# A state-space mixer on one core: decayed copies of C, and carried products added up in the diagonal products' bank

## What was changed

The decays `exp(A_cs)` are made once at the opening by ScalarE, written to DRAM and sent back per tile and head as rows to all 128 partitions. Per tile VectorE (head 0) and GpSimd (head 1) multiply them by C. The carried products use these copies, per head, and add to the diagonal products in `psD`. ScalarE's exponential per tile, VectorE's multiplication of the carried products and GpSimd's addition go away. In the tail of a group the projection of B's first half comes ahead of the first output product. The step counts of the semaphores follow.

```diff
+    es_d = nc.dram_tensor("decays_from_chunk_start", [H, T], F32, kind="Internal").ap()
-        E, _ = put("decay_in", [P, NB, NCH, P], F32)
-        ER, _ = put("decay_rows", [P, NB, NCH - 1, P], F32)
+        CE, _ = put("C_decayed", [P, 2, NB, NCH - 1, P], F32)
...
             def decay_rows(t):
                 for h in range(2):
-                    sp.dma_start(ER[h * HP:(h + 1) * HP].rearrange("p b c i -> p b (c i)"),
-                                 cs_d[bass.ds(2 * t + h, 1)].rearrange("a (b c) -> a b c", b=NB)[:, :, P:]
-                                 .to_broadcast([HP, NB, (NCH - 1) * P])).then_inc(e_in, 16)
+                    sp.dma_start(CE[:, h].rearrange("p b c i -> p b (c i)"),
+                                 es_d[bass.ds(2 * t + h, 1)].rearrange("a (b c) -> a b c", b=NB)[:, :, P:]
+                                 .to_broadcast([P, NB, (NCH - 1) * P])).then_inc(e_in[h], 16)
...
+            sp.wait_ge(es_ok, NB)
+            sp.dma_start(es_d, dtS[3][:]).then_inc(es_out, 16)
+            sp.wait_ge(es_out, 16)
             decay_rows(0)
...
+                    sp.wait_ge(t_full["D"][1], BASE["D"][1] + t + 1)
+                    apart(sp)
+                    decay_rows(t + 1)
...
                             mm = pe.matmul(psD[rows, b, c * P:(c + 1) * P], HC[:, b * NCH + c, rows],
-                                           LM[:, h, b, c], start=True, stop=True)
-                    mm.then_inc(t_full["D"][b], 1)
+                                           LM[:, h, b, c], start=(c == 0), stop=False)
+                    mm.then_inc(diag_ok, 1)
+                for h in range(2):
+                    pe.wait_ge(ce_ok[h], t + 1)
                 for b in range(NB):
                     fill("X", b, 2)
                     for c in range(NCH - 1):
-                        k = (b * NCH + c + 1) * P
-                        mm = pe.matmul(psX[:, b, c * P:(c + 1) * P], ST[:, b, c], CT[:, k:k + P],
-                                       start=True, stop=True)
-                    mm.then_inc(t_full["X"][b], 1)
+                        for h in range(2):
+                            rows = slice(h * HP, (h + 1) * HP)
+                            mm = pe.matmul(psD[rows, b, (c + 1) * P:(c + 2) * P], ST[:, b, c, rows],
+                                           CE[:, h, b, c], start=False, stop=(c == NCH - 2))
+                    mm.then_inc(t_full["D"][b], 1)
...
-                share(0, 0)
                 if last:
+                    share(0, 0)
...
                 else:
-                    for b in range(NB):
-                        b_or_c(0, b)
+                    b_or_c(0, 0)
+                    share(0, 0)
+                    b_or_c(0, 1)
                     share(1, 0)
...
-                def decay_in():
-                    act.wait_ge(e_in, 32 * (t + 1))
-                    act.wait_ge(y_step, Y0 + 4 * t - 3)
-                    apart(act)
-                    act.activation(E[:, :, 1:NCH], ER[:], ACT.Exp).then_inc(e_ok, 1)
...
+                    for b in range(NB):
+                        cols = slice(b * S, (b + 1) * S)
+                        act.activation(dtS[3][:, cols], dtS[4][:, cols], ACT.Exp).then_inc(es_ok, 1)
...
-        def state_part(e, t, s):
-            y4 = YG[:, bass.ds(s, 1), :].rearrange("p a (b c i) -> p (a b) c i", b=NB, c=NCH)
-            for b in range(NB):
-                e.wait_ge(t_free["X"][b], BASE["X"][b] + PT["X"][b] * (t + 1))
-                e.wait_ge(t_free["D"][b], BASE["D"][b] + t + 1)
+        def decayed(e, t, h):
+            e.wait_ge(e_in[h], 16 * (t + 1))
             apart(e)
-            e.tensor_tensor(y4[:, :, 1:NCH], y4[:, :, 1:NCH], E[:, :, 1:NCH], ALU.add).then_inc(y_step, 1)
+            ce = CE[:, h].rearrange("p b c i -> p b (c i)")
+            e.tensor_tensor(ce, ce, CT[:].rearrange("p (b c) -> p b c", b=NB)[:, :, P:], ALU.mult).then_inc(ce_ok[h], 1)
...
 # VectorE, in a tile, behind the recurrence over the chunks
+                decayed(dve, t, 0)
                 if not last:
                     lo(raw_h, WTh, wth_hi, t + 3, wth_lo)
...
+                if end:
+                    lo(raw_b, WTbc[:, 0], wtb_hi, 2 * g + 3, wtb_lo)
                 dve.wait_ge(dh_ok, t + 1)
                 for b in range(NB):
                     dve.wait_ge(t_full["D"][b], BASE["D"][b] + t + 1)
                     y = YG[:, bass.ds(s, 1), b * S:(b + 1) * S].rearrange("p a t -> p (a t)")
                     dve.tensor_tensor(y, y, psD[:, b], ALU.add).then_inc(t_free["D"][b], 1)
-                for b in range(NB):
-                    dve.wait_ge(t_full["X"][b], BASE["X"][b] + 3 * t + 3)
-                    dve.wait_ge(e_ok, t + 1)
-                    dve.tensor_tensor(E[:, b, 1:NCH], E[:, b, 1:NCH],
-                                      psX[:, b, 0:(NCH - 1) * P].rearrange("p (c i) -> p c i", c=NCH - 1), ALU.mult
-                                      ).then_inc(t_free["X"][b], 1)
...
 # GpSimd, in a tile
                 if not first:
-                    state_part(pool, t - 1, s - 1)
+                    gated(pool, t - 1, s - 1, False)
...
                 if not first:
-                    gated(pool, t - 1, s - 1, False)
-                if not first:
                     squared(t - 1, s - 1, g)
+                if opening:
+                    pool.wait_ge(bc_ok, 2 * NB)
+                decayed(pool, t, 1)
```

More of the change, by code:

```diff
@@ L196, in macaron @@
         l_full, l_free = family("tail")
-        PT = {"R": (0, 0), "P": (2, 2), "X": (3, 3), "D": (1, 1)}
+        PT = {"R": (0, 0), "P": (2, 2), "X": (2, 2), "D": (1, 1)}
         PL = {"R": (0, 0), "P": (2, 2), "X": (2, 2), "D": (4, 4)}
@@ L224, in macaron @@
         btap_ok = sem("bc_tap_made"); bconv_st = sem("bc_conv_step"); bc_ok = sem("bc_made")
-        dif_ok = sem("causal_rows_made"); e_in = sem("decay_rows_in"); e_ok = sem("decay_in_made"); exp_ok = sem("decay_exp_made")
+        dif_ok = sem("causal_rows_made"); exp_ok = sem("decay_exp_made")
         m_ok = [sem(f"scores_made_head{h}") for h in range(2)]
+        es_ok = sem("decays_from_start_made"); es_out = sem("decays_written")
+        e_in = [sem(f"decay_rows_in_head{h}") for h in range(2)]; ce_ok = [sem(f"C_decayed_head{h}") for h in range(2)]
+        diag_ok = sem("diagonal_products_made")
         xd_ok = sem("hid_dt_decay_made"); st_step = sem("state_step")
@@ L377, in _ @@
             cs_rows(0, 1)
+            sp.wait_ge(wtg_lo, 1)
+            rows(sp, raw_g, 1, rawg_in)
+            sp.wait_ge(t_full["P"][0], BASE["P"][0] + 1)
+            out_rows(0, 0)
+            sp.wait_ge(es_ok, NB)
+            sp.dma_start(es_d, dtS[3][:]).then_inc(es_out, 16)
+            sp.wait_ge(es_out, 16)
             decay_rows(0)
@@ L384, in tile @@
             def tile(t, s, g, first, end, last, opening=False):
[L385 to L391, removed]
+                if not opening:
+                    if first:
+                        sp.wait_ge(t_full["X"][0], BASE["X"][0] + 2 * t + 1)
+                    else:
+                        sp.wait_ge(wo_hi, t)
+                    apart(sp)
+                    out_rows(t, s)
                 if not last:
@@ L396, in tile @@
                         cs_rows(t + 1, h)
[L397 to L402, removed]
+                    if not opening:
+                        sp.wait_ge(wtg_lo, t + 1)
+                        apart(sp)
+                        rows(sp, raw_g, t + 1, rawg_in)
                     sp.wait_ge(wth_lo, t + 3)
@@ L405, in tile @@
                     rows(sp, raw_h, HID0 + t + 3, rawh_in)
+                    sp.wait_ge(t_full["D"][1], BASE["D"][1] + t + 1)
+                    apart(sp)
+                    decay_rows(t + 1)
             def tail(g, last):
                 if last:
-                    sp.wait_ge(t_full["X"][1], BASE["X"][1] + PT["X"][1] * TILES)
-                    sp.wait_ge(e_ok, TILES)
+                    for b in range(NB):
+                        sp.wait_ge(t_full["D"][b], BASE["D"][b] + TILES)
                     load_down(sp, 1)
@@ L654, in tile @@
                     gate(1)
+                    chunk_ends()
                     group_products()
-                    chunk_ends()
                 elif not last:
@@ L753, in squares @@
                 def squares():
-                    pe.wait_ge(y_step, Y0 + 4 * TPG * (g + 1))
+                    pe.wait_ge(y_step, Y0 + 3 * TPG * (g + 1))
                     for i in range(2):
@@ L1010, in tap_next @@
                         act.wait_ge(dh_ok, t + 1)
-                        act.wait_ge(t_full["X"][b], BASE["X"][b] + 3 * t + 1)
+                        act.wait_ge(t_full["X"][b], BASE["X"][b] + 2 * t + 1)
                         act.wait_ge(t_full["P"][b], BASE["P"][b] + 2 * t + 1)
@@ L1065, in tile @@
                 decay_exp(1, 1)
-                decay_in()
                 if not last:
@@ L1076, in tile @@
                         d_hid(t + 1, s + 1)
```

(45 more changed lines are left out.)

## The program it belongs to

```python
hc, Ac = ...                       # hid * dt by chunk; A * dt by chunk and head
A_cs = cumsum(Ac, axis=-1)         # running sums inside a chunk
L = exp(segsum(Ac))
M = einsum('bcihn,bcjhn->bcijh', Ch, Bh) * L
Y_diag = einsum('bcijh,bcjhp->bcihp', M, hc)
states = einsum('bclhn,bhcl,bclhp->bchpn', Bh, exp(A_cs[..., -1:] - A_cs), hc)
prev_states = ...                  # recurrence over the chunks
Y_off = einsum('bclhn,bchpn,bhcl->bclhp', Ch, prev_states, exp(A_cs))
y = Y_diag + Y_off + D * hid
yg = y * silu(gate)                # then a norm by group, and the output projection
```

## Where the time went without the edit

| | us |
|---|---|
| median of 3 runs | 1633.49 (1630.98 to 1634.11) |
| the profiled execution | 1625.83, span 1623.9 |
| TensorE busy | 1598.4 |
| VectorE busy | 1224.1 |
| ScalarE busy | 1113.3 |
| GpSimd busy | 854.6 |

### Its profile

One profiled execution on the slowest core, in us unless ns is written; L12 is line 12 of the kernel. 1 busy time (PEld: TensorE's weight loads), 2 busy tenths in 40 slices (PEclk: granted clock), 3 DMA queues, 4 the chain that ended last, 5 costly groups with the idle time before them and its releaser, 6 DMA issues.

```text
span 1623.9 us, 35775 instructions
## 1 busy us (share of the span) xinstructions
PE 1598.4 (98%) x9704; PEld 1344.6 (83%) x9704; DVE 1224.1 (75%) x2334; ACT 1113.3 (69%) x2179; POOL 854.6 (53%) x560
## 2 busy tenths in 40 slices
PE   8989999999999999999999999999999999999998
PEld 7778888888888888888888888888888888888876
DVE  7888865887668874888748896588857887488855
ACT  6878935887278853888448882688627885388933
POOL 3167831777137760577507773277714776067820
PEclk9999999999999999999999999999999999999999
DMA  3254302443034420444014430244203432044301
GB/s 111 62 166 152 123 7 85 133 126 111 14 104 141 132 63 14 149 119 150 21 57 132 139 121 18 90 124 140 86 13 112 147 119 61 14 152 134 105 14 52
DMA packets 71996, 154.86 MB, mean 95 GB/s; under 512 B 8960, under 2 KB 25472, under 8 KB 71936
## 3 DMA queue, kind: packets, MB, share of 16 engines
q1 hardware_dynamic: 71936, 154.22, 30.6%
HBM read 151.57 MB, written 2.62 MB: 95 GB/s over the span
## 4 chain that ended last, share of the span: by engine, by line
PE 93%; DVE 3%; ACT 2%; issue 1%; DMA 1%; POOL 0%; DVEq 0%; SPq 0%; ACTq 0%; POOLq 0%
PE psP L448 47%; PE psD L739 21%; PE psD L676 7%; PE psX L683 6%; PE psX L639 5%; PE psX L618 3%; PE psR L456 1%; DVE hidT L1291 1%; PE psP L470 1%; DMA cs_rows<-running_sums 0%; PE psX L760 0%; ACT normed_first L821 0%; PE psX L463 0%; ACT residual L821 0%; PE psR L436 0%
## 5 line engine op out<-in xcount | busy, mean ns | idle before, releaser
L448 PE MATMUL psP<-hT_hi,wt_hid 128*128 128x512 f32 x1008 | 344.5, 403 | 0.0
L448 PE MATMUL psP<-hT_hi,wt_gate 128*128 128x512 f32 x1024 | 332.4, 395 | 4.9 <-DVE hidT L1291 4.9
L739 PE MATMUL psD<-wo_hi,yg_split 128*128 128x512 f32 x1024 | 327.2, 394 | 0.0
L1021 ACT ACTIVATE scores<-scores,neg_cs_tok 128x128 f32<-128x128 f32 x1024 | 319.0, 390 | 0.8
L1291 DVE SCALAR_TENSOR_TENSOR hidT<-psP,conv_w,hidT 128x511 f32<-128x511 f32 x378 | 282.0, 748 | 39.1 <-ACT hidT L807 14.5
L1675 POOL TENSOR_SCALAR_AFFINE_SELECT scores<-cs_rows 128x1024 f32<-128x1024 f32 x128 | 152.5, 1213 | 252.9 <-PE psD L676 193.4
L997 ACT ACTIVATE yg_split<-yg 128x512 fp32r<-128x512 f32 x128 | 79.9, 631 | 279.6 <-PE psD L739 225.0
L1706 POOL TENSOR_TENSOR hid_dt_decay<-hid_dt,decay_tok 128x384 f32<-128x384 f32 x128 | 104.0, 833 | 291.8 <-DVE hid_dt L1452 250.5
L448 PEld LDWEIGHTS psP<-hT_hi,wt_gate 128*128 128x128 f32 x1024 | 192.4, 188 | 44.6 <-DVE hidT L1291 3.2
L739 PEld LDWEIGHTS psD<-wo_hi,yg_split 128*128 128x128 f32 x1024 | 193.4, 189 | 41.5 <-DVE yg_split L1419 1.2
L448 PEld LDWEIGHTS psP<-hT_hi,wt_hid 128*128 128x128 f32 x1008 | 189.5, 188 | 37.3
(11 more groups left out here) (211 smaller groups left out, 2820.4 us busy)
## 6 DMA issues: line engine op xcount, KB each, us to landing
cs_rows<-running_sums SPq DMA_DIRECT2D x128, 512.0 KB, 5.3
decay_rows<-running_sums SPq DMA_DIRECT2D x128, 192.0 KB, 3.4
raw_hid<-in_in_proj_t SPq DMA_DIRECT2D x66, 256.0 KB, 2.6
raw_gate<-in_in_proj_t SPq DMA_DIRECT2D x64, 256.0 KB, 5.6
wo_raw<-in_out_proj_t SPq DMA_DIRECT2D x64, 256.0 KB, 3.0
residual<-in_x SPq DMA_DIRECT2D x4, 512.0 KB, 5.2
raw_b<-in_in_proj_t SPq DMA_DIRECT2D x8, 256.0 KB, 2.7
raw_c<-in_in_proj_t SPq DMA_DIRECT2D x8, 256.0 KB, 2.8
```

The source lines that it names most:

```text
L448: last = pe.matmul(dst, w, h[:, a, cols], start=(n == 0), stop=(n == 3 * KD - 1))
L739: mm = pe.matmul(psD[:, m % 2], y, w[:, kt], start=(hf == 0 and n == 0), stop=(hf == 1 and n == 11))
L1021: last_i = act.activation(LM[:, h, b, c], LM[:, h, b, c], ACT.Exp, bias=nct[:, k, bass.ds(2 * t + h, 1)])
```

## Expected

TensorE was taken as the bound, busy 1598 of 1624 us. 64 x (0.6 + 0.07) = 43 us plus a guessed 4, with under 1 us saved, gave 1633 + 45 = 1678 us, range 1655 to 1702.

## Measured

Change in run time: +2.5%.

| | before, us | changed, us |
|---|---|---|
| median | 1632.24 of 4 runs (1630.48 to 1634.11) | 1672.39 of 4 runs (1669.75 to 1674.89) |
| the profiled execution, its span | 1625.83, 1623.9 | 1672.22, 1670.3 |
| ratio to before | | 1.0252, 95% interval 1.0232 to 1.0272 |

The change makes the kernel 40 us slower. The profiled execution of before lies 6 us under the median of its runs, so the two profiles are 46 us apart where the medians lie 40 apart; what follows compares tiles, not ends.

A forecast was written before the change was run, and what follows sets the result against it.

The forecast's parts named there:

- The wait per tile: Before the carried products: VectorE's decayed copy of C takes about 0.95 us against 0.48 slack, so TensorE starts 0.6 us late.
- The loss comes back in every tile: In all 64 tiles: TensorE gates VectorE's next start, so the 0.6 us returns in each.
- GpSimd's copy is early enough: In each tile: GpSimd's list keeps its length and its half of the copies is ready over 2 us early.
- TensorE's own products, 0.07 us per tile: Carried products: twelve of 64 columns take 1.43 us against 1.36 for six of 128, 0.07 us more per tile.
- End tiles and opening, 4 us, a guess: Group end tiles (split of B's weights ahead of TensorE's first block) and opening (decays written and reread): 4 us more.
- The way to no loss, shorter convolutions: VectorE's convolution steps beside GpSimd get 0.6 us shorter per tile; kernel ends near 1634 us; chance of within 0.2%: 0.07.
- what the last tile saves: In the last tile: a saving of under 1 us.

## Afterwards

### Why the prediction was right, and which of its terms were off

The main cause is a wait that the change puts in front of TensorE. TensorE was busy for 98% of the span, so the work that left ScalarE, VectorE and GpSimd bought nothing, while VectorE's multiplication of C by the decays (0.95 us) ended too late for TensorE, whose carried products then started 0.51 us later in a tile. With that one multiplication moved to GpSimd the kernel took 1637.3 us, 1.0060 of the kernel before (1628.86 us on the chip of that run), instead of 1.0252: 31 of 41 us were gone with nothing changed in the products, the bank or the transfers. The other 9.8 us sit mainly at the ends of the groups.

Point by point:

- **The wait per tile.** Forecast 0.6 us late; measured 0.51: the step from the diagonal to the carried products grew from 1.90 to 2.41 us. The old slack of 0.48 us between the last state and the carried products was read rightly from the timeline, and the copy's length was forecast as measured (0.95 us); the prediction took it from a product of 512 elements in 0.68 us, which in plain proportion would have given 1.02. The hand-over to TensorE was set at 0.2 us, for which no line was given, and took 0.13.
- **The loss comes back in every tile.** It did: from carried block to carried block a tile took 17.22 us instead of 16.63. VectorE still idles 1.29 us for TensorE's transposes, so its time behind them sets the tile. With a second copy on VectorE the kernel went to 1.0685 of before: one more copy per tile, 71 us more.
- **GpSimd's copy is early enough.** It ended 3.5 us ahead of its use, against over 2 forecast; GpSimd alone could make both in time in a middle tile.
- **TensorE's own products, 0.07 us per tile.** Too large by the trace, not decided by the time. With only the pairs of heads put into the kernel before, a tile took 16.63 us as before: the block grew by 0.05 us, but began 0.1 us sooner behind the diagonal products. The whole kernel took 1.0016 of its time (1.0000 to 1.0032), 0 to 5 us, which does not exclude 64 x 0.07 = 4.5 us. Together, wait and products were forecast at 0.67 us per tile, and the tile grew by 0.59.
- **End tiles and opening, 4 us, a guess.** The sum was too small and its parts were wrong. At the opening TensorE waits 1.65 us for the copy, but a stall of some 4 us in the second tile of the kernel before is almost gone, and after three tiles both kernels stand at 123.1 to 123.2 us. The kernel before waited there behind rows of the running sums that were 7.7 us on their way; the changed kernel also issues two weight loads of the opening earlier (at 64.5 and 65.1 us, against 81.5 and 80.1). That this ended the stall is likely and was not tried by itself. In the last tile of each group it is more: summed over 8 groups, the way from the transposes to the diagonal products grew by 11.7 us, and the first blocks of the tails wait 2.4 us in all for the split of B's weights, which the prediction had named. There VectorE splits the group's output between two tiles and starts the next tile late; two such splits took 3.48 us in the changed kernel, beside GpSimd's multiplication by the gate, against 2.93 or some 1.3 us before, depending on the group. VectorE has no idle time there, so the slower split of the output weights (1.58 us instead of 0.75) delays it too. With both copies on GpSimd, 10.8 of the 11.7 us stay, and the trace puts new waits nearly only at these places. That the new position of GpSimd's multiplication by the gate, beside the split, is the cause is read from the trace; it was not tried by itself.
- **The way to no loss, shorter convolutions.** It didn't come: a convolution step took 747 ns on average against 748.

The prediction's terms add up to 43 + 4 = 47 us, 46 with what the last tile saves; the 45 of its forecast is a slip of 1 to 2 us. The mechanism, a late copy in every tile, was right, but that the sum came so near the measured 40 us is in part luck, because the terms erred on both sides. In the two profiles the steps around the carried products grew by 32.7 + 7.2 = 40 us, against the 43 forecast; the ends of the groups cost 11.7 us, against a guess of 4 that held the opening too; and some 5 us, most of them in the second tile, came back unforeseen.

One later expectation failed outright: with VectorE's copy moved ahead of the scores the kernel should have stayed at 1672 us, and it took 1722.94 (1.0590 of the kernel before). The copy met GpSimd's addition of squares and took 2.28 us instead of 0.95. The Trainium skill's page "SBUF — State Buffer" ("Who interferes with whom") says that VectorE instructions with two SBUF inputs contend with a GpSimd instruction that reads SBUF; the trace agrees, since the copy ends 0.82 us after GpSimd's addition does.

### What to carry to other kernels

Where one engine is full, read for every new operand the time at which its last part is ready and the time at which the full engine asks for it: 0.48 us of slack against 0.95 us of new work leave a loss of 0.47 us per tile, where 0.51 were measured, and the work saved elsewhere counted for nothing. Put new work on an engine that would otherwise idle until the full engine's next step (GpSimd here, with 3.3 us), not into the chain of work that the full engine waits for between two of its steps. Before an elementwise product of two SBUF operands is moved in VectorE's list, look at what GpSimd does at that time.

### What the runs showed of the hardware

- The same VectorE product of 128x768 from two SBUF operands took 0.95 us with GpSimd idle and 2.28 us when it started during a GpSimd addition; GpSimd's product behind it then took 2.56 instead of 1.86 us. VectorE's products with one operand in PSUM (scores, 2.47 us for four) took the same beside GpSimd's product.
- Twelve products with 64 columns of weights, in pairs for the two halves of the bank's rows, took no more of a tile than six with 128 columns: 16.63 us per tile with either.
- Rows from DRAM went from 192 to 384 KB per transfer and from 3.4 to 4.8 us to landing, and the DMA traffic from 154.86 to 180.37 MB; no wait of TensorE is put down to these transfers.
